# A graph network with 54 instead of 42 node groups kept in SBUF, and its output stage computed in the turned layout

## The chip, the cores and the metric

The kernel runs on one core of a Trainium2 chip, in one launch. The metric is the device time of that launch in microseconds. The core has five engines that work side by side and wait for one another through semaphores: TensorE (PE, with its weight loads PEld), VectorE (DVE), ScalarE (ACT), GpSimd (POOL) and SyncE (SP, which here only issues DMAs). SBUF is the working memory of 128 partitions, PSUM the memory that PE writes.

## The reference

There are 50000 nodes with 128 features each, and 50000 edges with a source, a destination and 128 attributes. Cut to what matters:

```python
h = relu(layernorm(x))
# layer 0: attention over edges, then two batch norms around an MLP
score = exp(clip((K_h[src] * Q_h[dst] / 4 * E_e).sum(-1), -5, 5))   # 8 heads of 16
wV, Z = segment_sum(V_h[src] * score, dst), segment_sum(score, dst)
h1 = batchnorm(h + wV / (Z + 1e-6))
x2 = x + batchnorm(h1 + relu(h1 @ W1 + b1) @ W2 + b2)
# layer 1: graph convolution
f = relu(layernorm(x2))
hs = segment_sum((f * out_deg ** -0.5)[src], dst)
total = in_deg ** -0.5 * hs
out = x2 + (total + f) @ W_self + (total * f) @ W_inter
```

The last line holds because the sum over edges of f[src] * f[dst] with one destination is f of that node times the sum over f[src].

## The kernel before

Nodes go through the kernel in 97 groups of 512 (128 partitions with 4 nodes each) and a last one of 84 x 4. Seven stages follow one another, with a barrier between them:

1. **prepare**: loads indices and weights, clears the table of sums in DRAM.
2. **edge stage** (`edge_stages`): 195 steps of 256 edges and a tail. POOL gathers rows of x for both ends of each edge and adds messages into a table in DRAM, for every 128 edges two indirect DMAs that gather and one that adds. In between lie normalisation, projections, scores and messages. It also writes h for all nodes and finds the order of edges by destination.
3. **residual stage** (`residual_stage`): per group loads h and the table (256 and 288 KB), and writes h1, turned (features on partitions), `h1T`.
4. **MLP** (`mlp_stage`) on `h1T`, result `zT`.
5. **normed stage** (`normed_stage`): batch norm, turned back, plus x: x2; then g, the rows that the convolution gathers.
6. **convolution** (`convolution_stage`): 391 gathers of 128 edge rows in order of destination, summed on PE by one-hot matmuls into blocks of 256 nodes. ACT copies each finished block out of PSUM (L1764), clears its bank (L1766), and stores pairs to `sums` in DRAM (L1770).
7. **output stage** (`output_stage`): the last line of the reference.

h1T, zT and x2 are stored to DRAM and loaded again by the next stage, except for the first KEPT groups, which stay in one SBUF tensor, `resident`. KEPT is 42 (7 x RING) of 98; these are called kept groups here, the others moved groups. During prepare and the edge stage the first 37 and a half groups' worth of `resident` holds one-hot tiles (`tile_hot`).

`walk` writes out, for each engine, which step of which group comes when: in [(0, norm), (2, evacuate)] an engine does norm of group u and then evacuate of group u - 2. Most groups run in loops of six (RING) groups, one lap for one turn of the ring buffers, with a branch at the end. An instruction waits for semaphores in the order in which its engine reaches it; what stands behind a waiting one waits too.

In the output stage before, of each group: SP loads `total` (the sums) and, if it is moved, x2 (L1833, L1839); DVE multiplies `total` by the degree factor, L1900, into `hs`; ACT computes `h` from x2 by four instructions, L1877; DVE multiplies hs and h, L1906, into `times`; POOL adds them, L1856, into `plus`; PE turns both, 8 transposes, L1937; ACT copies the two turned tiles out of PSUM, L1889; PE multiplies them by W_self and W_inter, 8 products that show as 16 matmul records, L1951 and L1953; DVE adds x2, L1918; SP stores, L1844. DVE does the result of group u - 3 before its own scaling of group u.

## Time and profile before

| | before |
|---|---|
| median of 3 runs | 3574.16 us (3570.21 to 3574.67) |
| profiled execution | 3574.94 us, span 3573.2 us |
| mean granted TensorE clock | 0.855 |
| busy: PE, PEld | 2430.9 us (68%), 1840.4 us (52%) |
| busy: DVE, ACT, POOL | 2487.9 us (70%), 1912.7 us (54%), 2381.8 us (67%) |
| DMA | 486.39 MB, 136 GB/s on average |
| edge stage ends, residual stage starts | 1912.9, 1918.5 us |
| MLP, normed stage, convolution, output stage start | about 2102, 2448, 2741, 3253 us |

The span runs from the first to the last instruction. The busy shares are averages over stages with different limits, and no engine stands out in them. They have to be read stage by stage. A window of the profile gives the busy time of each engine in a stretch of time, with the granted clock as a share of full speed and the share of time that the 16 DMA engines were busy; a share slightly over 1 is a full one.

### The profile page before, as it was taken

The page shows a single profiled execution, that of the slowest core. Times are in us where ns is not written, and L with a number is a line of the kernel's source. Part 1 is how long each engine was busy: PE and PEld are TensorE (multiplying, and loading weights), DVE is VectorE, ACT ScalarE, POOL GpSimd, SP SyncE. Part 2 cuts the span into 40 slices and gives each one's busy share as a digit, 9 for nine tenths or more (in the row PEclk, how much of TensorE's full clock was granted, in tenths as well). Part 3 has the DMA queues.
Part 4 walks back from the last instruction along what each step waited for, and adds up shares of the span by engine and source line. Part 5 has one row for each costly group of instructions (what it writes and reads, how often), then busy time and mean ns, then how long its engine had stood idle before and what let it go on. Part 6 is the DMA issues. An engine that isn't in the chain of part 4 may idle for free. (4 is left out here: it accounts for less than half of the span.)

```text
span 3573.2 us, 65261 instructions
## 1 busy us (share of the span) xinstructions
PE 2430.9 (68%) x13325; PEld 1840.4 (52%) x13325; DVE 2487.9 (70%) x9840; ACT 1912.7 (54%) x5706; POOL 2381.8 (67%) x2165
## 2 busy tenths in 40 slices
PE   4566666666666666666665679995334777888898
PEld 3454455554454554454543544442222656777888
DVE  9666666666666766666676866667886445567998
ACT  0455555555555555555554534446996012456887
POOL 0577777777777777777774567775732777774343
PEclk9888888888888888888887989997555799899999
DMA  8344444444444444444446940354696223444576
GB/s 336 71 90 91 89 84 89 89 90 90 89 89 89 90 90 88 88 88 88 90 91 205 395 186 7 116 154 148 211 368 247 65 86 101 124 142 141 176 251 222
DMA packets 316341, 486.39 MB, mean 136 GB/s; under 512 B 61962, under 2 KB 138922, under 8 KB 312726
## 3 DMA queue, kind: packets, MB, share of 16 engines
q1 hardware_dynamic: 193364, 350.90, 29.0%
q0 software_dynamic: 106336, 106.13, 17.5%
q10 hardware_dynamic: 16354, 26.27, 2.0%
q8 instruction: 91, 1.49, 0.2%
q14 instruction: 196, 1.61, 0.1%
HBM read 278.83 MB, written 204.24 MB: 135 GB/s over the span
## 5 line engine op out<-in xcount | busy, mean ns | idle before, releaser
L694 POOL DMA_INDIRECT rows_in<-in_x_dram,ends x782 | 767.7, 982 | 345.4 <-issue 237.0
L700 POOL DMA_INDIRECT table<-group,target x391 | 632.7, 1618 | 158.5 <-issue 116.2
L1786 PE MATMUL bank<-e_g,e_hot 128*128 x2344 | 392.4, 319 | 127.0 <-DVE e_hot L1747 114.6
L1657 POOL DMA_INDIRECT order<-pair,order_at x391 | 374.5, 958 | 154.1 <-issue 130.4
L1727 POOL DMA_INDIRECT e_g<-g,e_order x391 | 375.2, 960 | 121.8 <-issue 107.9
L1786 PEld LDWEIGHTS bank<-e_g,e_hot 128*128 128x128 f32 x2344 | 336.6, 212 | 183.0 <-issue 165.9
L1747 DVE TENSOR_SCALAR e_hot<-e_wide,e_key,block_base 128x256 f32<-128x256 f32 x586 | 264.3, 452 | 238.9 <-PE bank L1786 96.5
L956 ACT ACTIVATE h<-rows_in,negmean 128x128 f32<-128x128 f32 (+1 forms) x782 | 249.8, 390 | 292.4 <-DVE negmean L747 291.9
L1080 PE MATMUL bank<-message,same 128*128 128x144 f32 (+1 forms) x782 | 186.8, 374 | 242.6 <-DVE message L812 123.4
L1063 PE MATMUL bank<-Wkv,hT 128*128 128x256 f32 (+1 forms) x782 | 295.2, 464 | 77.3 <-ACT hT L983 77.3
L1099 PE MATMUL bank<-base_high,ident_h 128*128 128x196 f16 x391 | 114.0, 292 | 321.3 <-DVE chosen L839 314.5
L763 DVE TENSOR_TENSOR same<-bank,dst_f 128x256 f32<-128x256 f32 x196 | 83.1, 424 | 347.8 <-PE bank L1043 336.6
L736 DVE BATCH_NORM_STATS2 stat<-rows_in 128x6 f32<-128x128 f32 (+1 forms) x782 | 170.1, 280 | 167.6 <-DMA rows_in<-in_x_dram,ends 167.0
L1080 PEld LDWEIGHTS bank<-message,same 128*128 128x128 f32 (+1 forms) x782 | 139.1, 241 | 286.6 <-DVE message L812 146.0
L1764 ACT ACTIVATE e_acc<-bank 128x256 f32<-128x256 f32 x196 | 75.2, 384 | 348.9 <-PE bank L1786 342.7
L1856 POOL TENSOR_TENSOR f_total<-f_hs,f_h 128x512 f32<-128x512 f32 x98 | 124.7, 1272 | 201.1 <-DVE f_hs L1900 181.6
L1099 PEld LDWEIGHTS bank<-base_high,ident_h 128*128 128x128 f16 x391 | 43.0, 110 | 414.3 <-DVE chosen L839 384.5
L1646 PE MATMUL bank<-ident,d_zn 128*128 128x128 f32 x392 | 108.8, 433 | 177.0 <-ACT d_zn L1559 176.7
L1063 PEld LDWEIGHTS bank<-Wkv,hT 128*128 128x128 f32 (+1 forms) x782 | 139.3, 223 | 135.8 <-ACT hT L983 135.8
L1446 PE MATMUL bank<-c_y,W 128*128 128x512 f32 x392 | 185.1, 595 | 8.7 <-ACT c_y L1393 8.7
L948 ACT ACTIVATE q<-bank 128x256 f32<-128x256 f32 x196 | 75.2, 384 | 210.8 <-PE bank L1067 210.7
L1458 PE MATMUL bank<-c_hidden,W 128*128 128x512 f32 x392 | 183.5, 591 | 0.0
(231 smaller groups left out, 7172.5 us busy)
## 6 DMA issues: line engine op xcount, KB each, us to landing
table<-a_zeros SPq DMA_DIRECT2D x26, 1084.5 KB
b_acc<-table SPq DMA_DIRECT2D x97, 288.0 KB
attr<-in_edge_attr_dram SPq DMA_DIRECT2D x195, 128.0 KB
xn<-in_x_dram SPq DMA_DIRECT2D x97, 256.0 KB
h_nodes<-hn SPq DMA_DIRECT2D x97, 256.0 KB
b_h<-h_nodes SPq DMA_DIRECT2D x97, 256.0 KB
d_xg<-in_x_dram SPq DMA_DIRECT2D x97, 256.0 KB
g<-d_g SPq DMA_DIRECT2D x97, 256.0 KB, 4.0
```

The source lines that it names most:

```text
L694: pool.indirect_dma_start(rows_in[0:s.rows, s.slot, j, end, :], None, x, bass.IndirectOffsetOnAxis(ends[0:s.rows, 2 * s.index + j, end:end ...
L700: pool.indirect_dma_start(table, bass.IndirectOffsetOnAxis(target[0:s.rows, 2 * s.index + j:2 * s.index + j + 1], 0), group[0:s.rows, s.sl ...
L736: last = dve.bn_stats(stat[0:s.rows, s.slot, a, :], rows_in[0:s.rows, s.slot, a // 2, a % 2, :])
L956: last = act.activation(h[0:r, s.slot, a, :], rows_in[0:r, s.slot, a // 2, a % 2, :], ACT.Relu, bias=negmean[0:r, s.slot, a:a + 1])
L1063: pe.matmul(kv[s.slot][0:r, j, :, :].rearrange("p a f -> p (a f)"), hT[:, s.slot, 2 * j, 0:r], k["Wkv"][:, :], start=True, stop=True)
L1080: last = pe.matmul(grp[0:r, j, :], same[0:r, s.slot, j, 0:r], message[0:r, s.slot, j, :], start=True, stop=True)
L1446: last = pe.matmul(up[s.bank][c][:, 0:w], k["W1"][:, c * D:(c + 1) * D], y[:, s.slot, 0:w], start=True, stop=True)
L1458: last = pe.matmul(down[s.bank][:, 0:w], k["W2"][:, c, :], hidden[:, s.slot, c, 0:w], start=c == 0, stop=c == 1)
L1657: pool.indirect_dma_start(k["order"], bass.IndirectOffsetOnAxis(k["order_at"][0:r, t:t + 1], 0), k["pair"][0:r, t, :], None).then_inc(stor ...
L1727: pool.indirect_dma_start(g[0:r, t % GR, :], None, k["g"], bass.IndirectOffsetOnAxis(order[0:r, t, 0:1], 0)).then_inc(landed[t % GR], 16)
L1747: dve.tensor_scalar(hot[:, i % HR, :], wide[:, :], key[:, bass.ds(tile, 1)], k["block_base"][:, i:i + 1], ALU.subtract, ALU.is_equal)\
L1786: last = pe.matmul(spans[:, bass.ds(bank + 4 * c, 4), :].rearrange("p a n -> p (a n)"), hot[:, i % HR, c * P:(c + 1) * P], rows, start=Fal ...
```

## The change

KEPT goes from 42 to 54. The 12 more groups of `resident` need 24 KB a partition. The edge stage gives them: seven of its buffers (`rows_in`, `attr`, `h`, `hT`, `attrT`, `xn`, `hn`, 24 KB together) are no tensors of their own any more but views of groups 42 to 53 of `resident`, which nothing else uses until the residual stage.

In the convolution ACT applies the degree factor as it copies a block out: two copies of 128 columns, each with a column of factors, in place of one of 256. So `sums` holds the scaled sums.

The output stage turns h and the loaded sums first, and combines them turned. ACT copies only h out of PSUM; DVE multiplies and adds, reading the sums from PSUM and h from SBUF. POOL has nothing left to do. DVE now does the result one group behind, not three, and ACT copies one group behind, not two.

```diff
@@ -47,7 +47,7 @@
 RING = 6
-KEPT = 7 * RING
+KEPT = 9 * RING
@@ -563,17 +563,21 @@
-        rows_in = sb("rows_in", [P, 2, 2, 2, D])
-        attr = sb("attr", [P, 2, 2, D])
+        def lent(first, last, pattern, **sizes):
+            return k["resident"][:, first:last, :].rearrange("p a n -> p (a n)").rearrange(pattern, **sizes)
+        rows_in = lent(42, 44, "p (s t c d) -> p s t c d", s=2, t=2, c=2)
+        attr = lent(52, 53, "p (s t d) -> p s t d", s=2, t=2)
...
-        h = sb("h", [P, 2, 4, D])
-        hT = sb("hT", [P, 2, 4, P])
-        attrT = sb("attrT", [P, 2, 2, P])
+        h = lent(44, 46, "p (s t d) -> p s t d", s=2, t=4)
+        hT = lent(46, 48, "p (s t d) -> p s t d", s=2, t=4)
+        attrT = lent(53, 54, "p (s t d) -> p s t d", s=2, t=2)
@@ -607,8 +611,8 @@
-        xn = sb("xn", [P, 2, 4, D])
-        hn = sb("hn", [P, 2, 4, D])
+        xn = lent(48, 50, "p (s t d) -> p s t d", s=2, t=4)
+        hn = lent(50, 52, "p (s t d) -> p s t d", s=2, t=4)
@@ -1761,12 +1765,16 @@
                     act.sem_inc(held, 1)
-                    act.activation(acc[:, b % AR, :], banks[:, b % BR, 0:WIDE], ACT.Copy).then_inc(acc_ready, 1)
+                    rows = P if s < NG else NR
+                    for c in range(2):
+                        last = act.activation(acc[0:rows, b % AR, c * P:(c + 1) * P],
+                                              banks[0:rows, b % BR, c * P:(c + 1) * P], ACT.Copy,
+                                              scale=k["in_deg"][0:rows, 2 * b + c:2 * b + c + 1])
+                    last.then_inc(acc_ready, 1)
                     act.wait_ge(acc_ready, b + 1)
                     act.activation(banks[:, b % BR, 0:WIDE], zeros[:, :], ACT.Copy).then_inc(banks_clear, 1)
@@ -1803,23 +1811,20 @@
-        total = sb("total", [P, R, 4, D])
         hs = sb("hs", [P, R, 4, D])
         h = sb("h", [P, R, 4, D])
-        plus = total
-        times = sb("times", [P, R, 4, D])
-        bothT = sb("bothT", [P, R, 2, 512])
+        hT = sb("hT", [P, 2, 512])
+        plusT = sb("plusT", [P, R, 512])
+        timesT = sb("timesT", [P, R, 512])
         res = sb("res", [P, R, 4, D])
...
-        bank_plus, bank_times, bank_out = k["bank"][0:2], k["bank"][2:4], k["bank"][4:6]
+        bank_hs, bank_h, bank_out = k["bank"][0:2], k["bank"][2:4], k["bank"][4:6]
@@ -1827,11 +1832,9 @@
                     free = s.ago(R)
                     if s.had(R):
-                        sp.wait_ge(plus_turned, free)
-                        sp.wait_ge(times_ready, free)
-                    sp.dma_start(total[0:s.rows, s.slot, 0:s.tiles, :], node_rows(k["sums"], s))\
-                        .then_inc(sums_landed[s.slot], 16)
+                        sp.wait_ge(hs_turned, free)
+                    sp.dma_start(hs[0:s.rows, s.slot, 0:s.tiles, :], node_rows(k["sums"], s))\
+                        .then_inc(hs_landed[s.slot], 16)
@@ -1847,27 +1850,14 @@
-            @block.gpsimd
-            def _(pool):
-                def add_rows(s):
-                    r, n = s.rows, s.tiles
-                    pool.wait_ge(hs_ready, s.done)
-                    pool.wait_ge(h_ready, s.done)
-                    pool.tensor_tensor(plus[0:r, s.slot, 0:n, :], hs[0:r, s.slot, 0:n, :],
-                                       h[0:r, s.slot, 0:n, :], ALU.add).then_inc(plus_ready, 1)
-                walk(pool, NG, RING, [(0, add_rows)], NODE_SIZES)
...
-                    free = s.ago(R)
                     if not s.kept:
                         act.wait_ge(x_landed[s.slot], s.moved())
                     if s.had(R):
-                        act.wait_ge(plus_ready, free)
-                        act.wait_ge(times_ready, free)
+                        act.wait_ge(h_turned, s.ago(R))
@@ -1880,31 +1870,25 @@
                 def evacuate(s):
                     w = s.width
-                    free = s.ago(R)
-                    for c, (bank, turned, ready) in enumerate(((bank_plus, plus_turned, plusT_ready),
-                                                               (bank_times, times_turned, timesT_ready))):
-                        act.wait_ge(turned, s.done)
-                        if s.had(R) and c == 0:
-                            act.wait_ge(product_ready, free)
-                        act.activation(bothT[:, s.slot, c, 0:w], bank[s.bank][:, 0:w], ACT.Copy)\
-                            .then_inc(ready, 1)
-                walk(act, NG, RING, [(0, norm), (2, evacuate)], NODE_SIZES, KEPT)
+                    act.wait_ge(h_turned, s.done)
+                    if s.had(2):
+                        act.wait_ge(plus_ready, s.ago(2))
+                    act.activation(hT[:, s.bank, 0:w], bank_h[s.bank][:, 0:w], ACT.Copy).then_inc(hT_ready, 1)
+                walk(act, NG, RING, [(0, norm), (1, evacuate)], NODE_SIZES, KEPT)
...
-                def scale_sums(s):
-                    r, n = s.rows, s.tiles
-                    full, free = s.landed(), s.ago(R)
-                    dve.wait_ge(sums_landed[s.slot], full)
-                    dve.tensor_tensor(hs[0:r, s.slot, 0:n, :], total[0:r, s.slot, 0:n, :],
-                                      spread(cols(k["in_deg"], s, 4), D), ALU.mult).then_inc(hs_ready, 1)
-                    dve.wait_ge(h_ready, s.done)
-                    dve.wait_ge(hs_ready, s.done)
+                def combine(s):
+                    w = s.width
+                    dve.wait_ge(hs_turned, s.done)
+                    dve.wait_ge(hT_ready, s.done)
                     if s.had(R):
-                        dve.wait_ge(times_turned, free)
-                    dve.tensor_tensor(times[0:r, s.slot, 0:n, :], hs[0:r, s.slot, 0:n, :],
-                                      h[0:r, s.slot, 0:n, :], ALU.mult).then_inc(times_ready, 1)
+                        dve.wait_ge(product_ready, s.ago(R))
+                    dve.tensor_tensor(timesT[:, s.slot, 0:w], bank_hs[s.bank][:, 0:w], hT[:, s.bank, 0:w],
+                                      ALU.mult).then_inc(times_ready, 1)
+                    dve.tensor_tensor(plusT[:, s.slot, 0:w], bank_hs[s.bank][:, 0:w], hT[:, s.bank, 0:w],
+                                      ALU.add).then_inc(plus_ready, 1)
@@ -1919,38 +1903,41 @@
-                walk(dve, NG, RING, [(3, result), (0, scale_sums)], NODE_SIZES, KEPT)
+                walk(dve, NG, RING, [(0, combine), (1, result)], NODE_SIZES, KEPT)
...
                 def turn(s):
                     r = s.rows
-                    free = s.ago(2)
-                    for rows, bank, ready, turned, read in (
-                            (times, bank_times, times_ready, times_turned, timesT_ready),
-                            (plus, bank_plus, plus_ready, plus_turned, plusT_ready)):
-                        pe.wait_ge(ready, s.done)
-                        if s.had(2):
-                            pe.wait_ge(read, free)
-                        for j in range(s.tiles):
-                            last = pe.transpose(bank[s.bank][:, j * r:(j + 1) * r],
-                                                rows[0:r, s.slot, j, :], k["ident"][0:r, 0:r])
-                        last.then_inc(turned, 1)
+                    pe.wait_ge(h_ready, s.done)
+                    if s.had(2):
+                        pe.wait_ge(hT_ready, s.ago(2))
+                    for j in range(s.tiles):
+                        last = pe.transpose(bank_h[s.bank][:, j * r:(j + 1) * r],
+                                            h[0:r, s.slot, j, :], k["ident"][0:r, 0:r])
+                    last.then_inc(h_turned, 1)
+                    pe.wait_ge(hs_landed[s.slot], s.landed())
+                    if s.had(2):
+                        pe.wait_ge(plus_ready, s.ago(2))
+                    for j in range(s.tiles):
+                        last = pe.transpose(bank_hs[s.bank][:, j * r:(j + 1) * r],
+                                            hs[0:r, s.slot, j, :], k["ident"][0:r, 0:r])
+                    last.then_inc(hs_turned, 1)
                 def product(s):
                     r = s.rows
-                    free = s.ago(2)
-                    pe.wait_ge(plusT_ready, s.done)
-                    pe.wait_ge(timesT_ready, s.done)
+                    pe.wait_ge(times_ready, s.done)
+                    pe.wait_ge(plus_ready, s.done)
                     if s.had(2):
-                        pe.wait_ge(res_ready, free)
+                        pe.wait_ge(res_ready, s.ago(2))
                     for j in range(s.tiles):
                         o = bank_out[s.bank][0:r, j * D:(j + 1) * D]
-                        pe.matmul(o, bothT[:, s.slot, 0, j * r:(j + 1) * r], k["Ws"][:, :], start=True,
+                        pe.matmul(o, plusT[:, s.slot, j * r:(j + 1) * r], k["Ws"][:, :], start=True,
                                   stop=False)
-                        last = pe.matmul(o, bothT[:, s.slot, 1, j * r:(j + 1) * r], k["Wi"][:, :],
+                        last = pe.matmul(o, timesT[:, s.slot, j * r:(j + 1) * r], k["Wi"][:, :],
                                          start=False, stop=True)
```

PE in the output stage, one group of the last laps, before. Names: `bank` is PSUM, `f_` marks tiles of this stage, `ident` the unit matrix by which a tile is turned, Ws and Wi the two weights. The Ws and Wi rows come four times each.

```order
L1932 REGISTER_ALU
L1937 MATMUL bank<-ident,f_times 128x128 x4
L1937 MATMUL bank<-ident,f_total 128x128 x4
L1951 MATMUL bank<-Ws,f_bothT 128x128
L1953 MATMUL bank<-Wi,f_bothT 128x128
```

The same place after the change:

```order
L1912 REGISTER_ALU
L1917 MATMUL bank<-ident,f_h 128x128 x4
L1925 MATMUL bank<-ident,f_hs 128x128 x4
L1938 MATMUL bank<-Ws,f_plusT 128x128
L1940 MATMUL bank<-Wi,f_timesT 128x128
```

The number and shape of PE's instructions stay; what is turned is now an input of the combination and no longer its outcome.

DVE at the start of the output stage, before (f_res is the result, of the group three back):

```order
L1900 TENSOR_TENSOR f_hs<-f_total,in_deg 128x512
L1906 TENSOR_TENSOR f_times<-f_hs,f_h 128x512
L1900 TENSOR_TENSOR f_hs<-f_total,in_deg 128x512
L1906 TENSOR_TENSOR f_times<-f_hs,f_h 128x512
L1900 TENSOR_TENSOR f_hs<-f_total,in_deg 128x512
L1906 TENSOR_TENSOR f_times<-f_hs,f_h 128x512
L1918 TENSOR_TENSOR f_res<-bank,resident 128x512
```

DVE at the same place after the change:

```order
L1888 TENSOR_TENSOR f_timesT<-bank,f_hT 128x512
L1890 TENSOR_TENSOR f_plusT<-bank,f_hT 128x512
L1888 TENSOR_TENSOR f_timesT<-bank,f_hT 128x512
L1890 TENSOR_TENSOR f_plusT<-bank,f_hT 128x512
L1902 TENSOR_TENSOR f_res<-bank,resident 128x512
```

DVE still has three operations a group; the first two read PSUM now, and the first result follows after two groups.

ACT in the convolution, before (`e_acc` is the copied block, the second row clears the bank):

```order
L1762 REGISTER_ALU
L1764 ACTIVATE e_acc<-bank 128x256
L1766 ACTIVATE bank<-e_zeros 128x256
L1770 DMA sums<-e_acc 128x512
L1762 REGISTER_ALU
```

ACT at the same place after the change:

```order
L1766 REGISTER_ALU
L1770 ACTIVATE e_acc<-bank,in_deg 128x128 x2
L1775 ACTIVATE bank<-e_zeros 128x256
L1778 DMA sums<-e_acc 128x512
L1766 REGISTER_ALU
```

One copy became two, ahead of the same clearing and the same store.

## Rows read from the trace of the kernel before

**Rows 1.** windows of the stages; the first line names the columns

```profile
core 0: us, PE busy (x) PEld busy (x) DVE busy (x) ACT busy (x) POOL busy (x), PEclk, DMA share, GB/s
200.00:1850.00 1650.00, 1054.33 (x5790) 825.04 (x5790) 1129.04 (x6429) 922.06 (x3258) 1297.28 (x1086) 0.85 0.44 89
1935.00:1985.00 50.00, 38.18 (x275) 29.10 (x273) 48.81 (x104) 33.63 (x104) 36.47 (x35) 1.00 1.05 389
2005.00:2095.00 90.00, 57.77 (x349) 45.30 (x347) 65.45 (x130) 38.79 (x129) 45.52 (x44) 0.87 1.03 396
2130.00:2280.00 150.00, 150.00 (x351) 66.45 (x350) 92.97 (x132) 60.84 (x88) 111.92 (x117) 1.00 0.11 29
2290.00:2420.00 130.00, 130.00 (x304) 57.57 (x303) 83.01 (x114) 54.83 (x76) 95.95 (x102) 1.00 0.50 154
2470.00:2570.00 100.00, 38.85 (x140) 24.91 (x140) 82.28 (x447) 96.22 (x243) 75.91 (x80) 0.50 0.58 182
2590.00:2730.00 140.00, 55.55 (x200) 35.55 (x200) 117.36 (x641) 133.76 (x347) 27.65 (x29) 0.50 1.03 370
2760.00:3220.00 460.00, 358.09 (x2140) 307.33 (x2140) 242.40 (x535) 134.06 (x349) 349.15 (x364) 0.91 0.34 103
3260.00:3550.00 290.00, 263.86 (x2190) 246.71 (x2190) 273.81 (x275) 240.80 (x552) 115.83 (x92) 0.99 0.63 211
```

**Rows 2.** timeline of a steady output group: start us, us, engine, line, operation

```profile
3452.69 0.68 DVE L1918 TENSOR_TENSOR f_res<-bank,f_x 128x512 f32<-128x512 f32 x1
...
3452.90 0.65 PE L1937 MATMUL bank<-ident,f_times 128*128 128x128 f32 x4 [0.36 <-DVE f_times L1906]
...
3453.82 0.39 PE L1951 MATMUL bank<-Ws,f_bothT 128*128 128x128 f32 x2
...
3454.02 1.08 ACT L1889 ACTIVATE f_bothT<-bank 128x512 f32<-128x512 f32 x2 [0.54 <-PE bank L1937]
...
3454.04 1.27 POOL L1856 TENSOR_TENSOR f_total<-f_hs,f_h 128x512 f32<-128x512 f32 x1 [1.83 <-DVE f_hs L1900]
...
3454.15 1.71 DVE L1906 TENSOR_TENSOR f_times<-f_hs,f_h 128x512 f32<-128x512 f32 x1 [0.19 <-DVE f_hs L1900]
...
3454.99 1.64 ACT L1877 ACTIVATE f_h<-f_x,shift,scale 128x128 f32<-128x128 f32 x4
...
3455.39 0.39 PE L1953 MATMUL bank<-Wi,f_bothT 128*128 128x128 f32 x2
...
3455.81 0.69 DVE L1918 TENSOR_TENSOR f_res<-bank,f_x 128x512 f32<-128x512 f32 x1
```

**Rows 3.** instructions of tile f_hs: count, duration ns min/median/max, first and last start

```profile
L1900 DVE TENSOR_TENSOR f_hs<-f_total,in_deg x98: 673/678/693, 3255.5 to 3562.4; 128x512 f32<-128x512 f32 x97, 84x512 f32<-84x512 f32 x1
```

**Rows 4.** waits in the output stage, 3260 to 3560 us: total us, times, longest

```profile
PEld bank L1937 <- issue: 8.9, 15, 0.7
...
ACT f_h L1877 <- DMA f_x<-x: 0.5, 1, 0.5
```

**Rows 5.** timeline, start of the output stage

```profile
3253.02 4.72 ACT L1877 ACTIVATE f_h<-resident,shift,scale 128x128 f32<-128x128 f32 x12 [2.86 <-PEq L233]
...
3255.48 0.69 DVE L1900 TENSOR_TENSOR f_hs<-f_total,in_deg 128x512 f32<-128x512 f32 x1 [7.51 <-DMA f_total<-sums]
```

**Rows 6.** timeline of DVE, end of the output stage

```profile
3569.41 0.69 DVE L1918 TENSOR_TENSOR f_res<-bank,f_x 84x512 f32<-84x512 f32 x1 [1.05 <-PE bank L1953]
```

**Rows 7.** timeline of ACT, end of the convolution

```profile
3237.64 0.38 ACT L1764 ACTIVATE e_acc<-bank 128x256 f32<-128x256 f32 x1 [0.40 <-PE bank L1786]
...
3238.83 0.38 ACT L1764 ACTIVATE e_acc<-bank 128x256 f32<-128x256 f32 x1 [0.39 <-PE bank L1786]
```

**Rows 8.** groups of instructions: an ACT line with one column operand, count, busy, mean ns

```profile
L956 ACT ACTIVATE h<-rows_in,negmean 128x128 f32<-128x128 f32 (+1 forms) x782 | 249.8, 390 | 292.4 <-DVE negmean L747 291.9
```

**Rows 9.** waits in the convolution, 2760 to 3250 us: DVE for a cleared bank

```profile
DVE e_hot L1747 <- ACT bank L1766: 19.7, 36, 1.7
```

**Rows 10.** waits in the edge stage, 200 to 1850 us: POOL's own issue

```profile
POOL rows_in L694 <- issue: 220.6, 724, 0.3
```

13 lines of the change are left out of this document (5 added, 8 removed).

## The prediction

> **What bounds the kernel now.** I read the windows by stage first [rows 1]. The reader is to look there for the engine that is busy all the time, and for the DMA share.
> - Edge stage (200 to 1850 us): POOL is busy 1297.3 of 1650 us and spends 220.6 us more on its own issue in front of the gathers alone [rows 1, 10], 92% in all. POOL's issuing of indirect DMAs sets the pace.
> - Residual stage: DMA share 1.05 and 1.03 at 389 and 396 GB/s. POOL issues one instruction a group, so a kept group takes 50/35 = 1.43 us, a moved one 90/44 = 2.05 us. DVE is nearly full too in the kept part (48.8 of 50 us).
> - MLP: PE is busy 150 of 150 and 130 of 130 us. With 8 matmuls a group that is 3.42 us for a kept group and 3.42 for a moved one.
> - Normed stage: ACT is busy 96.2 of 100 and 133.8 of 140 us. With 4 transposes a group: 2.86 us kept, 2.80 us moved.
> - Convolution: POOL issues 364 gathers in 460 us, one in 1.26 us; ACT is busy 134 of 460 us.
> - Output stage: DVE is busy 273.8 of 290 us, PE 263.9.
>
> The timeline of one output group [rows 2] says why DVE is full. From result to result (3452.69 to 3455.81) a group takes 3.12 us. In it stand f_res 0.68, f_hs 0.68 [rows 3] and f_times 1.71. The first two are the same kind of operation on as many elements as the third; f_times runs beside POOL's addition (3454.04, 1.27 us) and is 2.5 times as long. PE's own work is less: the turns start at 3452.90 and the product at 3453.82, 0.92 us; the last of eight pairs starts at 3455.39, so a pair takes (3455.39 - 3453.82)/7 = 0.224 us and the product 1.79. Together 2.71 us, and 0.41 us of each group PE waits.
>
> **Residual stage.** Twelve groups keep their h1T: 12 x (2.05 - 1.43) = -7.4 us. The bounds: nothing, if DVE, which has 1.2 us to spare in 50, were what sets the 1.43; -7.9 us, if only bytes count (12 x 262 KB at 396 GB/s). I take -7.4, since the kept rate holds both limits already.
>
> **MLP.** Twelve loads and stores less, hidden under a full PE in both halves: 0 [rows 1].
>
> **Normed stage.** Twelve zT loads and x2 stores less. DMA stood at its limit there (1.03), but ACT was full with it, and a kept group even takes 0.06 us more: 12 x 0.06 = +0.7 us. Bounds -1 and +1.
>
> **Edge stage.** The lent buffers lie at other addresses, above what the one-hot tiles occupy in the same memory. Count and order of its instructions stay; POOL's issue covers everything else, and lending costs 0.
>
> **Convolution.** ACT's copy of a block (0.38 us [rows 7]) becomes two copies of 128 columns with a column of scales. The trace has no such copy; the nearest is L956, 128 columns with one column operand, 390 ns [rows 8]. Two in a row overlap by about 0.1, as the four of L1877 do (1.64 us for four): 0.68 us, +0.30 us a block, 59 us more of ACT over 196 blocks. Over most of the stage ACT is idle 70% of the time and POOL's gathers set the pace. At its end blocks come every 1.19 us [rows 7], of which ACT idles 0.39, so 0.30 still fits. What is left is the last block, +0.3, and some jitter: I take +0.7. The low end is 0. The high end: the 36 waits of DVE that the profile puts down to a cleared bank [rows 9], each 0.30 longer, +10.8; I take the low one since those waits add up to 19.7 us under POOL's fixed pace, which catches up.
>
> **Output stage.** POOL's addition and the 1.71 us operation go. DVE now has two operations with one operand in PSUM, and f_res: by the row of f_res (0.68, started 0.60 apart) about 1.9 to 2.1 us a group. ACT has norm 1.64 and one copy of 0.54 (half of 1.08 [rows 2]), 2.1 us after overlap. PE issues the same 8 transposes and 8 products, 2.71 us. So PE is the longest, if no loop of waits is longer. I follow one group from the start of its turn, 0:
> - h is turned at 0.66 and ACT can copy it from about 0.8 to 1.4 (it has done the norm of the group after by then);
> - hs is turned by 1.1; DVE multiplies and adds from 1.5 to 2.8;
> - PE, meanwhile, multiplies the group before (0.92 to 2.71) and turns the next (2.71 to 3.63). The product of this group is due at 3.63 and its operands are there at 2.9: 0.7 us to spare;
> - DVE adds the result of the group before at 2.9 to 3.6; its next pair is due at 1.5 + 2.71 = 4.2: 0.6 us to spare.
>
> Queued behind each new wait: on PE, behind the wait for h and for the landed sums, stand the other turn and the product of the group before; on ACT the copy stands behind the next norm, which waits for x2. SP's loads stand behind the store of the group six back, ready 6.35 us after its turn began, so they leave 6 x 2.71 - 6.35 = 9.9 us before the turn. x2 is wanted some 4.5 us earlier. Today ACT waits for x2 once, 0.5 us in all [rows 4]. DMA: 786 KB a moved group in 2.71 us is 290 GB/s, below the 396 of the residual stage.
>
> The loop's branch is a cost PE now shows. PE idles on "issue" 15 times, once a lap of six groups, 8.9 us in all and 0.7 us at most [rows 4]; today that lies in its wait for DVE. It is worth between 0 and 8.9 us; I take half, +4.5 (0.3 a lap).
>
> The Trainium skill (GPSIMD Engine Reference, Specifications) says that POOL shares its SBUF interfaces with VectorE and that they contend where a DVE instruction has two SBUF inputs. The trace agrees with 1.71 against 0.68; by it the new operations, with one SBUF input and an idle POOL, cost 0.68 each, which is the sum above. Against the change speaks Runtime: NRT & Kernel Launch (Instruction fetch mechanics): a taken branch out of the fetched pages stalls the engine for a DMA fetch. By the row this is 0.7 us a lap at most.
>
> Sum: f_hs starts first at 3255.5 and last at 3562.4 [rows 3], 97 periods in 306.9 us. Now 97 x 2.71 + 4.5 = 267.4: -39.5. The start still hangs on the first landed sums (3255.48 [rows 5]); I add 1.0 for first groups on a PE that has just rested. The end: from the last f_hs to the end of the last f_res is 3569.41 + 0.69 - 3562.4 = 7.7 us [rows 3, 6]; now turn 0.92, two products 3.58, latency and result 0.8, 5.3: -2.4. Output stage: -40.9.
>
> In all -40.9 - 7.4 + 0.7 + 0.7 = -46.9. The profiled execution took 3574.94 us (span 3573.2), 0.8 above the median of the runs, 3574.16. 3574.94 - 46.9 = 3528.0; against the median 3527.3. I forecast 3528.
>
> **Rivals.**
> - *A loop of waits sets the period.* If what I count as 0.6 to 0.7 us to spare is eaten by latencies (two operations that read PSUM, ACT in order between norm and copy, moved groups waiting for x2), the period is nearer 2.95: 97 x 2.95 = 286.2, output -20.7 + 1.0 - 2.4 = -22.1, in all -28, 3547. For it: kept and moved groups wait on three engines in turn. Against it: each engine's sum leaves a fifth of the time.
> - *The output stage doesn't gain.* The period stays at 3.1, because sums and x2 land late at the higher rate, or PE's idle time was not DVE's doing. Then residual and the shorter tail are left: -8, 3567. Against it: PE's wait is named, f_times, and DMA's share there is 0.63.
> - *Slower: PE loses its clock.* The whole output stage now hangs on PE. At half its clock (0.50, as granted in the normed stage where PE is busy 39%, against 0.99 here [rows 1]) PE's group takes 5.4 us; over all groups that is 97 x (5.42 - 3.16) = +219, 3747. It decides from about a fifth of the stage on: 97 x 2.71 x 0.18 = 47 us eat the whole gain. Against it: PE waits less than before, and at 150 of 150 us busy in the MLP the clock was 1.00.
> - *The change doesn't do what it says* in the residual stage: DVE holds the kept groups back and nothing comes of 7.4. That is +7, inside my range.
>
> **How the numbers follow.** Forecast 0.72; loop of waits 0.14; no gain in the output stage 0.08; slower 0.04, with any effect of the lent addresses on the edge stage (half of the time, so 3% there would do it); 0.02 for gain and loss cancelling. The low end: no branch cost (-4.5), no cold start (-1), a pair of turns a little faster: 3518. The high end: branch +4.4, convolution +10, and the loop of waits as far as 3547: 3549. 0.2%, 7 us, is about what a measurement of this kernel can tell from no change. Faster by more: 0.72 + 0.14 + 0.07 = 0.93; within: 0.02; slower: 0.05.
>
> **What would show it.** Right: output stage some 268 us between first and last turn, PE over 95% busy and DVE near 65%, f_timesT and f_plusT at 0.65 to 0.7 us, residual stage 7 us shorter, MLP and normed unchanged, ACT's copies near 0.39 us with the convolution no longer than before. Wrong: a period over 2.85 with PE idle on DVE or ACT (first rival), on landed sums or x2 (second), a clock below 0.95 (third), or an edge stage that moved by more than 3 us.

## The result, and the profile after

The changed kernel takes 3515.05 us (median of 4 runs, 3511.7 to 3519.39), the kernel before in the same comparison 3573.17 (3570.21 to 3574.67): a ratio of 0.9839, with a 95% interval of 0.9822 to 0.9856. It is faster by 1.6%, through the mechanism that was forecast, but by 58 us and not by 47. The time lies 3 us below the low end of the range, 3518. The profiled execution took 3514.50 us, with a span of 3512.8.

Where the time went, in us. Each stage begins with its first own instruction on DVE; the output stage runs from ACT's first f_h to the end of the span.

| stage | before | after | difference | forecast |
|---|---|---|---|---|
| up to the end of the edge stage | 1918.6 | 1916.5 | -2.1 | 0 |
| residual | 183.4 | 174.6 | -8.8 | -7.4 |
| MLP | 345.9 | 346.7 | +0.8 | 0 |
| normed | 293.6 | 293.4 | -0.2 | +0.7 |
| convolution | 511.5 | 512.8 | +1.3 | +0.7 |
| output | 320.2 | 268.8 | -51.4 | -40.9 |
| span | 3573.2 | 3512.8 | -60.4 | -46.9 |

The windows of the changed kernel, in the columns of [rows 1]: the edge stage, the kept groups of the residual stage, the convolution, and the kept and the moved groups of the output stage.

```profile
200.00:1850.00 1650.00, 1055.84 (x5807) 827.66 (x5805) 1129.52 (x6438) 925.41 (x3269) 1297.90 (x1089) 0.85 0.44 89
1935.00:1985.00 50.00, 38.38 (x276) 29.26 (x275) 49.69 (x104) 33.02 (x103) 36.63 (x35) 1.00 1.06 389
...
2770.00:3230.00 460.00, 360.20 (x2188) 308.04 (x2187) 244.49 (x548) 187.51 (x559) 346.92 (x363) 0.92 0.35 107
3265.00:3380.00 115.00, 115.00 (x1040) 115.00 (x1040) 85.78 (x131) 92.74 (x217) 0.00 (x0) 1.00 0.60 198
3400.00:3500.00 100.00, 100.00 (x904) 100.00 (x904) 74.63 (x114) 81.24 (x189) 0.00 (x0) 1.00 0.87 293
```

The last two rows are the result. PE is busy 115 of 115 and 100 of 100 us, where it was busy 263.9 of 290; DVE fell from 94% to 75%; POOL is gone. PE takes 904 matmul instructions in 100 us in the moved part and 1040 in 115 in the kept part, both 9.04 a us. With 24 a group (8 transposes, 8 products in two halves) that is 2.655 us a group, whether x2 is moved or not. The granted clock stays at 1.00. The first row says that the edge stage is the one of before, and the convolution's that ACT has 40% more to do (187.5 us for 134.1) while POOL takes 363 gathers in 460 us as before (364).

One steady group of the output stage, in the columns of [rows 2]:

```profile
3454.14 0.60 PE L1917 MATMUL bank<-ident,f_h 128*128 128x128 f32 x4
3454.34 0.69 DVE L1902 TENSOR_TENSOR f_res<-bank,f_x 128x512 f32<-128x512 f32 x1
3454.57 0.60 PE L1925 MATMUL bank<-ident,f_hs 128*128 128x128 f32 x4
3454.86 0.60 ACT L1876 ACTIVATE f_hT<-bank 128x512 f32<-128x512 f32 x1 [0.42 <-PE bank L1917]
3455.01 0.39 PE L1938 MATMUL bank<-Ws,f_plusT 128*128 128x128 f32 x2
...
3455.35 1.64 ACT L1867 ACTIVATE f_h<-f_x,shift,scale 128x128 f32<-128x128 f32 x4
...
3455.55 0.69 DVE L1888 TENSOR_TENSOR f_timesT<-bank,f_hT 128x512 f32<-128x512 f32 x1 [0.52 <-ACT f_hT L1876]
...
3456.16 0.68 DVE L1890 TENSOR_TENSOR f_plusT<-bank,f_hT 128x512 f32<-128x512 f32 x1
...
3456.80 0.60 PE L1917 MATMUL bank<-ident,f_h 128*128 128x128 f32 x4
```

From turn to turn 2.66 us: the two turns 0.87 (3454.14 to 3455.01), the product 1.79 (3455.01 to 3456.80). No PE row carries an idle time. ACT waits for PE, DVE for ACT and PE, and PE for nobody. The longest waits from 3255 to 3500 us (total us, times, longest) say the same: PE isn't among those who wait. In the whole stage it waits once, 6.3 us before its first turn, for the first h.

```profile
ACT f_hT L1876 <- PE bank L1917: 45.3, 92, 0.6
DVE f_timesT L1888 <- ACT f_hT L1876: 35.6, 92, 0.8
DVE f_res L1902 <- PE bank L1940: 23.8, 69, 0.5
ACT f_h L1867 <- DMA f_x<-x: 0.6, 2, 0.4
```

The new operations over the whole stage (count, ns min/median/max, first and last start), and the convolution's new copies:

```profile
L1888 DVE TENSOR_TENSOR f_timesT<-bank,f_hT x98: 508/692/693, 3247.8 to 3505.7; 128x512 f32<-128x512 f32 x97, 128x336 f32<-128x336 f32 x1
...
L1890 DVE TENSOR_TENSOR f_plusT<-bank,f_hT x98: 498/681/682, 3248.4 to 3506.1; 128x512 f32<-128x512 f32 x97, 128x336 f32<-128x336 f32 x1
...
L1770 ACT ACTIVATE e_acc<-bank,in_deg x392: 348/361/373, 2764.9 to 3240.3; 128x128 f32<-128x128 f32 x194, 84x128 f32<-84x128 f32 x2
```

### The profile page after: what moved, and what is told of

The parts are those of the page before. It is cut to its first block and busy times, and to the rows that moved or that the text cites. A ratio compares the mean times of both kernels' runs of the same rounds, so it can differ in the third digit from the quotient of the medians.

```text
span 3512.8 us, 64877 instructions
## 1 busy us (share of the span) xinstructions
PE 2406.5 (69%) x13325; PEld 1833.7 (52%) x13325; DVE 2383.0 (68%) x9840; ACT 1914.4 (54%) x5804; POOL 2255.6 (64%) x2067
## 3 DMA queue, kind: packets, MB, share of 16 engines
q14 instruction: 197, 1.61, 0.2%
## 5 line engine op out<-in xcount | busy, mean ns | idle before, releaser
L698 POOL DMA_INDIRECT resident<-in_x_dram,ends x782 | 764.7, 978 | 346.3 <-issue 237.2
L960 ACT ACTIVATE resident<-resident,negmean 128x128 f32<-128x128 f32 (+1 forms) x782 | 249.7, 390 | 290.8 <-DVE negmean L751 290.1
L1067 PE MATMUL bank<-Wkv,resident 128*128 128x256 f32 (+1 forms) x782 | 293.4, 461 | 76.2 <-ACT resident L987 76.2
L1770 ACT ACTIVATE e_acc<-bank,in_deg 128x128 f32<-128x128 f32 x392 | 122.4, 363 | 303.7 <-PE bank L1794 301.1
L740 DVE BATCH_NORM_STATS2 stat<-resident 128x6 f32<-128x128 f32 (+1 forms) x782 | 170.1, 280 | 166.3 <-DMA resident<-in_x_dram,ends 165.7
L1067 PEld LDWEIGHTS bank<-Wkv,resident 128*128 128x128 f32 (+1 forms) x782 | 137.8, 221 | 134.7 <-ACT resident L987 134.7
L1650 PEld LDWEIGHTS bank<-ident,d_zn 128*128 128x128 f32 x392 | 69.8, 216 | 215.8 <-ACT d_zn L1563 150.8
```

The lines of the kernel that those rows point to most:

```text
L698: pool.indirect_dma_start(rows_in[0:s.rows, s.slot, j, end, :], None, x, bass.IndirectOffsetOnAxis(ends[0:s.rows, 2 * s.index + j, end:end ...
L960: last = act.activation(h[0:r, s.slot, a, :], rows_in[0:r, s.slot, a // 2, a % 2, :], ACT.Relu, bias=negmean[0:r, s.slot, a:a + 1])
L1067: pe.matmul(kv[s.slot][0:r, j, :, :].rearrange("p a f -> p (a f)"), hT[:, s.slot, 2 * j, 0:r], k["Wkv"][:, :], start=True, stop=True)
L1650: last = pe.transpose(banks[s.bank][0:r, j * D:(j + 1) * D], zn[:, s.slot, j * r:(j + 1) * r], k["ident"][:, :])
```

## The experiments

Every ratio is against the kernel before as it ran beside that kernel; its median was 3568.85 us beside e1 to e4, 3570.14 beside e5 to e8, 3578.23 beside e9 and e10, 3571.48 beside e11 and 3576.27 beside e12. So medians of different groups of rows aren't to be compared with each other, and the stages are from one profiled execution each.

| run | median us | ratio and interval | residual | output | span |
|---|---|---|---|---|---|
| e1_kept_only | 3563.96 | 0.9987 (0.9978, 0.9996) | 175.9 | 322.1 | 3565.2 |
| e2_turned_only | 3513.33 | 0.9845 (0.9831, 0.9858) | 183.2 | 268.0 | 3511.6 |
| e3_add_on_dve | 3523.53 | 0.9872 (0.9856, 0.9887) | 182.8 | 276.5 | 3521.5 |
| e4_scale_in_conv | 3524.06 | 0.9873 (0.9858, 0.9888) | 182.8 | 272.7 | 3525.9 |
| e5_lent_only | 3571.14 | 1.0002 (0.9993, 1.0011) | 182.9 | 319.8 | 3568.8 |
| e6_pool_busy | 3512.31 | 0.9839 (0.9825, 0.9852) | 175.1 | 269.0 | 3509.5 |
| e7_kept60 | 3512.25 | 0.9834 (0.9821, 0.9848) | 170.3 | 269.0 | 3508.4 |
| e8_pe_unrolled | 3511.57 | 0.9834 (0.9820, 0.9847) | 175.6 | 269.0 | 3512.8 |
| e9_old_layout | 3529.35 | 0.9861 (0.9844, 0.9877) | 183.0 | 274.8 | 3533.1 |
| e10_norm_split | 3524.00 | 0.9852 (0.9830, 0.9874) | 171.4 | 268.5 | 3520.1 |
| e11_act_filled | 3509.91 | 0.9825 (0.9812, 0.9839) | 175.4 | 268.5 | 3511.7 |
| e12_x_ring_12 | 3526.28 | 0.9864 (0.9845, 0.9883) | 186.3 | 270.6 | 3527.0 |

Up to the end of the edge stage the traces need from 1911.0 us (e2) to 1924.7 (e9), with the same instructions, lent buffers or not: e2, e3 and e9 have their own and stand at 1911.0, 1911.6 and 1924.7. A difference of a few us in the whole span that sits there belongs to no change; so I read stages. A stage also varies a little from trace to trace: the residual stage took 182.8 to 183.4 us in the six kernels with 42 kept groups and 174.6 to 175.9 in the five with 54, and the old output stage 319.8 to 322.1 us.

**The two halves of the change, each alone**

e1 keeps 54 groups and lends the edge buffers, with the old output stage. With 54 kept its buffers no longer fit, so the turned pairs have a ring of 2:

```diff
-KEPT = 7 * RING
+KEPT = 9 * RING
-        bothT = sb("bothT", [P, R, 2, 512])
+        bothT = sb("bothT", [P, 2, 2, 512])
```

> The kernel before with 54 kept groups and the lent buffers, and the old output stage (its turned tiles in a ring of 2 instead of 6, since the 24 KB are needed; the copy of a group then waits for the product two back, which is done by then). Theory: the kept groups and the output stage add up, so this gives the residual stage's 9 us and nothing in the output stage: 3564 +- 3. Rival: part of the output stage's gain comes from the 12 x2 loads that it lost; then the output stage is shorter here by more than 3 us and the total is below 3560.

e2 is the opposite: the changed kernel with `KEPT = 7 * RING` and the edge stage's own buffers.

> The changed kernel with 42 kept groups and the edge stage's own buffers. Theory: output stage 269 us as in the changed kernel, all else as before: 3573 - 50 = 3523 +- 3. PE's period 2.66 us in kept and moved groups alike. Rival (kept groups matter to the output stage): its moved groups run slower than 2.70 us and the output stage is over 272.

Measured: e1 gains 7.5 us in the residual stage and nothing in the output stage (322.1). e2 has the whole gain of the output stage (268.0 against 268.8) and none in the residual one. The gains by the two ratios are 0.13 and 1.55%, together 1.68%, against 1.61% for the change. The two halves hardly touch each other in time. They are tied by space: beside 54 kept groups the old output stage was run only with the shorter ring of its turned pairs. In whole times the kept half can hardly be seen: e1's interval is 0.04 to 0.22%, and e2 (0.9845) can't be told from the changed kernel (0.9839). The whole of e2 was expected at 3523 +- 3 us and came out at 3513.33. In its profiled execution some 7.5 us of that lie ahead of the residual stage, where its code is that of the kernel before (1911.0 for 1918.6).

**What in the output stage brings it: two edits that leave the layout alone**

e3 moves POOL's addition to DVE. e4 puts the degree factor into the convolution's copies, so that DVE loses f_hs, and POOL keeps its addition.

```diff
 # e3
-            @block.gpsimd
-            def _(pool):
-                def add_rows(s):
-                    pool.tensor_tensor(plus[...], hs[...], h[...], ALU.add)
+                    dve.tensor_tensor(plus[...], hs[...], h[...], ALU.add)
 # e4
-                    dve.tensor_tensor(hs[...], total[...], in_deg[...], ALU.mult)
```

> The kernel before with POOL's addition moved to DVE behind the product of the two tiles: no new layout. Theory (the sharing of SBUF between POOL and DVE made f_times 1.7 us): f_times falls to 0.68, DVE has four operations of 0.6 to 0.68, 2.6 us with one wait, and the period falls from 3.12 to 2.7: output stage 275 us, total 3528. Rival (the turned layout is what counts, f_times is slow for its two SBUF inputs or for the wait on hs): f_times stays at 1.7, DVE needs 3.7 us a group, output stage 370 us, total 3620.

> The kernel before with the degree factor applied in the convolution (two copies a block on ACT) and the sums loaded straight into hs; POOL's addition and the old layout stay. Theory: f_times stays near 1.7 beside POOL, DVE has 1.7 + 0.6 = 2.3 to 2.5 us, so PE with 2.66 becomes the bound as well: output stage 272 us, convolution +1, total 3526. Rival (a loop of waits holds the old layout at 3.1, not DVE's sum): output stage over 300 us.

Measured: 276.5 and 272.7 us of output stage, so either edit alone gives most of the 51.4 us, 43.7 and 47.5. In e3 DVE does four operations a group and POOL none, and f_times takes its 0.69 us. From the groups of instructions of e3, 3290 to 3500 us (count, busy us, mean ns):

```profile
L1895 DVE TENSOR_TENSOR f_times<-f_hs,f_h 128x512 f32<-128x512 f32 x78 | 54.0, 692 | 10.1 <-DVE f_hs L1889 4.5 <-ACT f_h L1866 1.0
L1897 DVE TENSOR_TENSOR f_total<-f_hs,f_h 128x512 f32<-128x512 f32 x78 | 53.3, 683 | 0.0
L1889 DVE TENSOR_TENSOR f_hs<-f_total,in_deg 128x512 f32<-128x512 f32 x77 | 52.4, 681 | 0.0
```

So moving work onto the full engine relieved it: it got 0.68 us more and lost 1.02. What the overlap costs is seen in e4, in whose timeline the two meet by different amounts:

```profile
3455.71 1.28 POOL L1861 TENSOR_TENSOR f_plus<-f_hs,f_h 128x512 f32<-128x512 f32 x1 [1.50 <-ACT f_h L1882]
...
3456.73 0.81 DVE L1908 TENSOR_TENSOR f_times<-f_hs,f_h 128x512 f32<-128x512 f32 x1
3458.64 1.28 POOL L1861 TENSOR_TENSOR f_plus<-f_hs,f_h 128x512 f32<-128x512 f32 x1 [1.65 <-ACT f_h L1882]
...
3459.39 1.08 DVE L1908 TENSOR_TENSOR f_times<-f_hs,f_h 128x512 f32<-128x512 f32 x1
```

POOL ends at 3456.99 and 3459.92, f_times at 3457.54 and 3460.47: both 0.55 us later, whether it had started 0.26 or 0.53 us before POOL's end. In the kernel before it is the same: POOL ends at 3455.31, f_times at 3455.86 [rows 2]. A slower rate would make the distance grow with the overlap. It doesn't, so DVE as good as stands until POOL's operation is over. In the kernel before POOL starts first in all 98 groups, by 0.01 to 0.12 us, and f_times ends 0.55 us after it in all of them.

In e4 the order varies. The two overlap in 77 of 98 groups, and in 52 of these DVE starts first. Then it is POOL that waits, as here in the kept groups:

```profile
3303.95 0.68 DVE L1908 TENSOR_TENSOR f_times<-f_hs,f_h 128x512 f32<-128x512 f32 x1
...
3304.08 1.67 POOL L1861 TENSOR_TENSOR f_plus<-f_hs,f_h 128x512 f32<-128x512 f32 x1 [0.99 <-PE bank L1939]
```

f_times keeps its 0.68 us and ends at 3304.63, and POOL's addition takes 1.67 us instead of 1.28 and ends 1.12 us after f_times. In all 47 groups in which DVE starts first and the overlap is over 0.1 us, POOL ends 1.12 to 1.14 us after DVE. So whoever starts first isn't slowed, and the other stands. The two operations' lengths over the whole stage of e4:

```profile
L1908 DVE TENSOR_TENSOR f_times<-f_hs,f_h x98: 676/681/1757, 3255.9 to 3515.9; 128x512 f32<-128x512 f32 x97, 84x512 f32<-84x512 f32 x1
...
L1861 POOL TENSOR_TENSOR f_plus<-f_hs,f_h x98: 1265/1282/1767, 3256.0 to 3514.6; 128x512 f32<-128x512 f32 x97, 84x512 f32<-84x512 f32 x1
```

**POOL beside the new operations**

e6 gives POOL its addition back in the changed kernel, between fixed buffers and with an unused result.

```diff
+                    pool.wait_ge(h_turned, s.done)
+                    pool.tensor_tensor(extra[...], fixed[...], fixed[...], ALU.add)
```

> The changed kernel with an addition on POOL in each group of the output stage again (two SBUF inputs, 128 x 512, result unused), released when h is turned, so that it runs beside DVE's operations on PSUM. Theory: an instruction of DVE with one input in PSUM doesn't contend: f_timesT, f_plusT and f_res stay at 0.68 to 0.70 us, output stage 269 us. Rival: any work on POOL slows DVE: f_timesT or f_plusT goes to 1.2 us or more, DVE's group to over 2.66 us, output stage 290 us or more.

The two rows with the overlap, from its timeline:

```profile
3403.64 1.04 POOL L1863 TENSOR_TENSOR f_extra<-f_fixed 128x512 f32<-128x512 f32 x1 [1.62 <-PE bank L1934]
3404.37 0.69 DVE L1905 TENSOR_TENSOR f_timesT<-bank,f_hT 128x512 f32<-128x512 f32 x1 [0.52 <-ACT f_hT L1893]
```

They overlap by 0.31 us and f_timesT still takes 0.69. In 96 of the 98 groups f_timesT starts during POOL's addition, and in 96 f_res is still running when it starts. Neither takes over 0.70 us, POOL's addition takes 1.04 in all of them, and the stage takes 269.0 us. With one operand in PSUM, DVE doesn't wait for POOL nor POOL for DVE. Two limits of this test: f_plusT meets POOL in two groups only, and this addition, which reads the same buffer twice, is shorter than the old one (1.04 for 1.27 us). The turned layout would have gained even with POOL at work. It is the rule of the Trainium skill (GPSIMD Engine Reference, Specifications: contention where a DVE instruction has two SBUF inputs) seen from both sides. How the loser waits, e4 shows with its 0.55 and 1.13 us. The Trainium skill (SBUF — State Buffer, Who interferes with whom) calls the port pair that the two engines share an exclusive lock, and says of DVE's 2-port perf modes that whoever issues first has the pair for the whole instruction, while the other is blocked and not throttled. The traces agree with this form for an operation with two SBUF inputs.

**The lent buffers, more kept groups, the loop**

e5 is the kernel before with the edge buffers lent (and the ring of 2 of e1). e7 keeps 60 groups in the changed kernel, e8 writes PE's output walk out without a loop.

```diff
 # e7
-KEPT = 9 * RING
+KEPT = 10 * RING
 # and rings of 2 for b_hT, c_hidden, d_zn, f_plusT and f_timesT
 # e8
-                walk(pe, NG, RING, [(0, turn), (1, product)], NODE_SIZES)
+                walk(pe, NG, RING, [(0, turn), (1, product)], NODE_SIZES, unrolled=True)
```

> The kernel before with 42 kept groups, but the edge stage's seven buffers as views of a resident tensor of 54 groups (and the ring of 2 for the turned tiles of the output stage, for space). Theory: the addresses cost and give nothing; total within 4 us of before, edge stage between 1911 and 1919 us as in runs with unchanged edge code. Rival: the views speed the edge stage up by the 2 us seen after the change: edge stage at or below 1916 and total 2 us or more below before.

> The changed kernel with 60 kept groups; the space comes from rings of 2 instead of 6 for tiles that PE or DVE reads at once (b_hT, c_hidden, d_zn, f_plusT, f_timesT). Theory: six groups more at 0.6 us in the residual stage, -3 to -4 us there, nothing elsewhere: 3511. Rival: a shallow ring stalls a stage: MLP over 348, normed over 295 or output over 271 us, and the total is above that of the changed kernel.

> The changed kernel with PE's part of the output stage written out instead of in 15 laps. The prediction's step was 0.3 us a lap of branch, 4.5 us in all: then this gains 4 us or more in the output stage. Theory after the trace (PE and its weight loads never idle in the laps): the branch costs nothing, output stage 268 to 269 us as with the loop.

e5: 1.0002 with an interval of 0.09% to either side, so lending costs nothing that shows. e7: the residual stage falls by another 4.3 us for six groups, 0.7 each as for the first twelve (8.8/12); in whole times it can't be told from the changed kernel. e8: 269.0 against 268.8, so 15 laps of PE's loop cost nothing that shows.

**Is it the layout?**

e9 puts e3 and e4 together: POOL idle, three operations on DVE, the old layout.

```diff
 # against e4
-                    pool.tensor_tensor(plus[...], hs[...], h[...], ALU.add).then_inc(plus_ready, 1)
+                    dve.tensor_tensor(plus[...], hs[...], h[...], ALU.add).then_inc(plus_ready, 1)
```

> The kernel before (42 groups kept, rows layout in the output stage, ACT copies two tiles a group) with both edits of the runs before together: the degree factor goes into the convolution's copies, and the addition of h and the sums runs on DVE; GpSimd has nothing in the stage. Only the turned layout is missing. Theory: any way that takes GpSimd's addition out from beside DVE's multiplication, and leaves DVE below 2.66 us a group, makes TensorE the bound; DVE has then about 0.69 + 0.69 + 0.69 = 2.1 us a group and the output stage takes 268 to 271 us, the whole 3512 to 3517. So the layout itself brings nothing. Rival: the loop of waits through ACT's copies (2.6 us of ACT a group, as before) decides once the others are away: the output stage then takes 275 us or more, the whole 3519 or more, and the turned layout is what gives the last 5 to 8 us.

The theory fell: 274.8 us, 6.0 more than the changed kernel, at the border that the rival was given. Its kept groups run at PE's pace, its moved ones don't (3290 to 3370, 3420 to 3500; columns as in [rows 1]):

```profile
3290.00:3370.00 80.00, 80.00 (x724) 80.00 (x723) 57.04 (x92) 78.16 (x181) 0.00 (x0) 1.00 0.62 203
3420.00:3500.00 80.00, 78.56 (x696) 77.23 (x696) 54.66 (x88) 74.33 (x175) 0.00 (x0) 1.00 0.86 287
```

724 instructions in 80 us against 696: 2.65 and 2.76 us a group. The rival named ACT, full with 78.2 of 80 us. e11 tests that: it fills ACT of the changed kernel with an unused copy.

```diff
                     act.activation(hT[...], bank_h[...], ACT.Copy).then_inc(hT_ready, 1)
+                    act.activation(spare[...], fixed[...], ACT.Copy).then_inc(copied, 1)
```

> The changed kernel with one more copy of 128x512 on ACT in every group of the output stage (from a fixed SBUF buffer to an unused one, behind the copy that TensorE waits for), so ACT has about as much to do a group as with two copies of a pair in the old layout (92 of 100 us busy there in the moved part, against 81 in the changed kernel). Theory: what the turned layout brings beyond the two edits of e9_old_layout is ACT's slack. With some 2.6 us of ACT a group the kept groups stay at TensorE's 2.66, and the moved groups, where f_x lands late now and then, go to about 2.75; the output stage takes 272 to 276 us instead of 268.8 and the whole 3518 to 3523. Rival: TensorE, not ACT's slack, sets the period in the moved groups too, and the gap of e9_old_layout comes from the layout's own order of waits (rings of the sums and the additions); then the output stage stays at 269 us and the whole at 0.984 of before.

Its moved groups:

```profile
3400.00:3500.00 100.00, 100.00 (x905) 100.00 (x904) 74.20 (x113) 99.17 (x227) 0.00 (x0) 1.00 0.86 289
```

ACT is busy 99.2 of 100 us and PE loses nothing, 268.5 us in all. So ACT's fullness alone isn't it, and the theory of e11 fell too. Of the waits of e9's moved groups (3390 to 3520 us) one names something else:

```profile
ACT f_h L1869 <- DMA f_x<-x: 7.2, 14, 0.9
```

x2 lands late. SP issues a load behind the store of the group six back, 1.2 us after that group's result. In e9 a group holds its buffer of x2 from the start of its norm to the end of its result for 11.3 us (median from the timeline), in the changed kernel for 10.3, since the norm is followed directly by the turn and not by DVE. Of six periods of 2.66, 15.96 us, 3.5 are left for the load in e9 and 4.5 in the changed kernel. In the 17 norms of e9 that waited for x2, it was there 3.1 to 4.6 us after the load's issue, 4.3 in the median, so 3.5 is too little for most of them. The changed kernel waits for x2 twice, 0.6 us in all, after 4.7 and 4.9 us. e12 gives x2 and the results two groups more of lead (and has, for space, the turned pairs in a ring of 2 and `KEPT = 6 * RING`; its laps are twelve groups long).

```diff
-        R = RING
+        R = 2 * RING          # rings of x2 and res; the others stay at 6
-                walk(sp, NG, RING, [(0, load), (5, store)], NODE_SIZES, KEPT)
+                walk(sp, NG, R, [(0, load), (7, store)], NODE_SIZES, KEPT)
```

> The kernel of e9_old_layout (old layout, no GpSimd, three operations of DVE), with x2 and the results in rings of 12 instead of 6 in the output stage, so that SP issues a group's loads two groups earlier (behind the store of the group eight back); to make room, the turned pairs are in a ring of 2 and 36 groups are kept instead of 42, which costs the residual and normed stages about 4 us and leaves 61 moved groups in the output stage. Theory: the 6 us by which e9_old_layout's output stage (274.8) is longer than the changed kernel's (268.8) are x2 that lands late. There a group holds its x2 buffer 11.3 us, from the start of the norm to the result, against 10.3 in the turned layout; of six periods of 2.66 that leaves 3.4 us for the next load, which took 4.3 and more. With two groups more of lead the output stage takes 268 to 270 us though ACT is as full as before. Rival: something else in the old layout (the length of the pipe, ACT's two copies in a row, DVE's result behind the multiplication) makes it; then the stage takes 274 us or more.

```profile
3420.00:3500.00 80.00, 80.00 (x724) 80.00 (x724) 56.73 (x90) 78.45 (x182) 0.00 (x0) 1.00 0.90 297
```

The moved groups run at PE's pace, and ACT is as full as in e9's kept groups (78.5 of 80). No norm waits for x2 any more. The stage takes 270.6 us, 0.6 over the top of what the theory gave. That settles 4.2 of the 6.0 us as late loads; the other things that e12 changes have no run of their own. The 1.8 left lie in the start: from the first f_h to the first f_res e12 needs 10.0 us (3256.4 to 3266.4), the changed kernel 8.3 (3244.0 to 3252.3). Its way from norm to result is shorter. Open is why e9, with POOL idle, takes 2.1 us more than e4 (272.7), which has POOL's addition in the stage.

**A try at the next bound**

e10 is e7 with the normed stage's scaling split, columns 0 to 255 on ACT and the rest on DVE.

```diff
-                    act.activation(zn[:, s.bank, 0:w], of, ACT.Identity, ...)
+                    act.activation(zn[:, s.bank, 0:256], of[:, 0:256], ACT.Identity, ...)
+                    dve.tensor_scalar(zn[:, s.bank, 256:w], of[:, 256:w], ..., ALU.mult, ALU.add)
```

> The changed kernel with 60 groups kept (0.9834 of before, normed stage 294.0 us), and in the normed stage the scaling with the statistics is split: columns 0 to 255 of a group stay on ACT, the rest goes to DVE. Theory: ACT is the bound of the kept groups there, with 2.86 us a group, and goes to about 2.66, DVE from 2.35 to about 2.65; 60 kept groups by 0.2 us give 12 us, the moved groups are held by their transfers as before; the normed stage takes about 282 us and the whole about 3500. Rival: DVE becomes the bound or the extra wait between the two halves holds TensorE; the stage stays at 294 us or grows, the whole 3510 or more.

The rival was right. The normed stage took 302.4 us instead of 294.0. Kept groups, 2480 to 2560 us, first e7, then e10:

```profile
2480.00:2560.00 80.00, 30.07 (x108) 19.31 (x108) 65.04 (x355) 76.15 (x190) 60.54 (x64) 0.50 0.58 178
```

```profile
2480.00:2560.00 80.00, 28.47 (x104) 18.56 (x104) 68.86 (x366) 68.48 (x184) 60.79 (x64) 0.50 0.55 171
```

Neither engine is full now (68.9 and 68.5 of 80), and yet it is slower, 26 groups for 27. The waits of e10 (2480 to 2740 us) show that several engines wait for one another:

```profile
PE bank L1667 <- ACT d_zn L1565: 102.6, 57, 2.3
...
PE bank L1667 <- DVE d_zn L1611: 53.0, 28, 2.4
...
ACT d_g L1586 <- DVE d_gshift L1652: 20.7, 63, 0.6
```

PE, busy 28.5 of 80 us, waits for ACT's half 57 times and for DVE's 28 times; ACT waits for DVE's constants, which now stand behind DVE's half. Which of these waits holds the loop isn't taken apart by a run.

## Why the prediction was right in direction and short in size

- **Output stage, the mechanism: right.** The 1.71 us were POOL's doing, as e3, e4 and e6 show, and PE became the bound in the changed kernel: busy 100%, DVE 75%. "DVE near 65%" was too low: a group has some 1.98 us of DVE in 2.66.
- **Output stage, the size: this term failed.** It was forecast as 97 x 2.71 + 4.5 = 267.4 us from first to last operation of DVE; measured are 3505.7 - 3247.8 = 257.9, 9.5 less. Two terms of the sum were too large. About half is the branch: I had taken half of the 8.9 us of "issue" [rows 4] as a cost that PE would now show, +4.5. It is zero. PE's rows show no gap from the first turn to the end of the stage, and e8 without a loop is no faster. What the 8.9 us were, the trace of the kernel before tells. PE's first turn of a group waits for the end of f_times. Its weight load starts 0.05 us after that end within a lap, and 0.13 us after it in the 15 that are put down to "issue" (here f_times ends at 3455.86 [rows 2] and at 3452.77):

```profile
3451.06 1.71 DVE L1906 TENSOR_TENSOR f_times<-f_hs,f_h 128x512 f32<-128x512 f32 x1 [0.19 <-DVE f_hs L1900]
...
3452.89 0.42 PEld L1937 LDWEIGHTS bank<-ident,f_times 128*128 128x128 f32 x4 [0.55 <-issue]
...
3455.91 0.42 PEld L1937 LDWEIGHTS bank<-ident,f_times 128*128 128x128 f32 x4 [0.33 <-DVE f_times L1906]
```

So 0.08 us a lap, 1.1 us in all, came with the branch even there, and the rest was the wait for DVE under another name. The other half, 97 x 0.05 = 4.9, is the turn: 0.92 us was read between two starts of which the first, in [rows 2], follows an idle stretch (its row has 0.65 us for four transposes; the ones behind a busy PE have 0.60). A PE that is never idle makes the two turns in 0.87. A period for a full engine must be taken from a stretch in which it is full.
- **Start and end.** Start +1.3 (3.8 us from the first f_h to f_timesT, 2.5 to f_hs before [rows 5]); forecast +1.0, for a PE that has just rested. The granted clock was 0.50 from 3246 to 3250 us, and the first four transposes took 1.12 us. End: 7.7 us and 3.1 more to the end of the span before, 7.1 for both now, -3.7; forecast -2.4. With -49.0 for the periods this makes the -51.4 of the table.
- **Residual stage: right,** -8.8 for -7.4; e1 has -7.5, and the medians of the kernels with 42 and with 54 kept groups lie some 7.5 apart (182.95 and 175.4). The rival that nothing comes of the kept groups is out by that. What sets their pace stays open: it is the old one (35 operations of POOL in 50 us in both), with DVE busy 49.7 of 50 and a DMA share of 1.06. The forecast didn't need to know, since a kept group gains the distance between the two rates either way.
- **Convolution: right.** +1.3 for +0.7. The copy took 0.36 us and not 0.39, ACT had 53 us more to do over 460, and the gathers kept their pace, 363 for 364.
- **Edge, MLP, normed: right** within 1 us, but for 2.1 us in the edge stage, which differs by more than that between kernels with the same instructions.
- **The rivals.** No loop of waits came in, but it was close: in e9, one step longer from norm to result, it does, and costs 0.11 us a group. The condition that I gave it (0.6 to 0.7 us to spare on the way through the engines) wasn't the one that decides; it is the 1 us more for the load of x2. The prediction left that load 9.9 - 4.5 = 5.4 us; measured are 4.5 from issue to norm, which was just enough. PE kept its clock at 1.00 but for the first microseconds. The time for a lost clock, 3747, was added up wrongly: its +219 counts from the period of the kernel before and was put on top of the forecast; on the kernel before it gives some 3790. It changes neither the range nor a chance. The layout's own share over the cheapest edit (e4, 272.7) is 4 us of 51.

The range failed with its low end of 3518. It had room for the branch (4.5), for faster turns (some 4.5) and for the start (1). The first two used theirs whole: 3528.0 - 4.5 - 4.9 = 3518.6. The start used none. The range had no room for small terms that go the same way: edge stage -2.1, residual -1.4, normed -0.9, end -1.3, against MLP +0.8, convolution +0.6 and start +0.3, together -4.0. That gives 3514.6, and the profiled execution took 3514.50. The mechanism was forecast; that these small terms add up to just this is no merit of the sum, since the edge stage alone varies by more between kernels with the same code.

## What to carry to other kernels

Where an operation is far longer than its like, look for what overlaps it before moving work away from its engine: e3 relieved a full DVE by giving it POOL's addition. When an engine becomes the bound, its period is the sum of its instructions in a stretch where it is never idle, and idle time named "issue" isn't added to it before one has looked whether the engine was waiting for another all the same. Where two operations get in each other's way, the order in which they start decides which of them pays. And how far ahead a load leaves is the ring's length in periods less the time for which a group holds its buffer: shortening that hold by 1 us was worth some 4 us here. Giving ACT its second copy back (e11) cost nothing.

## What the runs showed of the hardware

- A DVE operation on two SBUF operands that starts while POOL's addition of two such tiles runs ends 0.55 us after POOL's. That holds in all 98 groups of the kernel before (overlaps from 1.15 to 1.27 us) and in the 18 of e4 with overlaps from 0.15 to 1.21 us, 1.7 to 1.8 us at worst against 0.68 alone. If DVE starts first, it keeps its 0.68 us and POOL ends 1.13 us after it (47 groups of e4, up to 1.77 us for 1.28). With one operand in PSUM neither is touched (692 ns for f_timesT with and without POOL beside it).
- PE kept 9.04 matmul instructions a us over 100 us beside 293 GB/s of transfers, and the laps of its loop cost it nothing (269.0 us written out, 268.8 looped). A PE that waits for DVE at the start of a lap began 0.13 us after DVE's end instead of 0.05 (the kernel before). The Trainium skill (Runtime: NRT & Kernel Launch, Instruction fetch mechanics) warns of a stall at a taken branch; in this stage no run shows one on a busy PE.
- An ACT that is busy 99.2 of 100 us didn't hold up a PE that is busy 100 of 100.
